# The third layer of a four-layer graph network: leaky step on ScalarE, rows in four buffers, whole-tile predicated copies

**Profiler page.** How to read it: one execution, slowest core, us unless ns; L and a number is a source line. 1 busy time by engine, 2 the same in 40 slices (tenths; PEclk the granted TensorE clock), 3 DMA queues, 4 the chain that set the end, 5 groups by cost and what they waited for, 6 DMA issues and landing times. The chain is left out here.

```text
span 1150.4 us, 21120 instructions
## 1 busy us (share of the span) xinstructions
PE 892.7 (78%) x6054; PEld 692.6 (60%) x6084; DVE 891.2 (77%) x2636; ACT 763.9 (66%) x1683; POOL 693.0 (60%) x996
## 2 busy tenths in 40 slices
PE   2588888888888888477777749898989898667775
PEld 1365555555555555256666637676777777556665
DVE  2678888888888887478888438889898987679993
ACT  1577777777777778187777437656666654288884
POOL 1346666666666668566565368676767674134543
PEclk9988888889888889689999869999999999789998
DMA  6544334444443420243232022121212120001111
GB/s 150 106 100 96 85 84 90 88 88 90 88 89 84 89 64 10 39 72 56 41 53 37 1 37 38 19 38 19 38 19 38 19 38 1 0 10 38 29 38 37
DMA packets 61506, 62.03 MB, mean 54 GB/s; under 512 B 7632, under 2 KB 48592, under 8 KB 61264
## 3 DMA queue, kind: packets, MB, share of 16 engines
q0 software_dynamic: 25344, 25.17, 15.3%
q1 hardware_dynamic: 36048, 35.52, 12.1%
HBM read 56.46 MB, written 4.19 MB: 53 GB/s over the span
## 5 line engine op out<-in xcount | busy, mean ns | idle before, releaser
L232 POOL TENSOR_SCALAR att_prob<-att_prob,att_rtotal 128x512 f32<-128x512 f32 x256 | 173.6, 696 | 112.1 <-DVE att_rtotal L300 112.1
L394 ACT ACTIVATE att_prob<-att_score,att_low 128x512 f32<-128x512 f32 x256 | 183.7, 720 | 72.7 <-DVE att_low L285 72.7
L285 DVE CUSTOM_DVE_ANT_0 att_score<-att_psS,att_away 128x512 f32<-128x512 f32 x256 | 170.1, 682 | 44.3 <-PE att_psS L479 26.7
L1034 DVE COPY_PREDICATED kinds_chosen<-kinds_is_kind,kinds_psS 128x256 f32<-128x256 uint16 x384 | 135.3, 439 | 37.9 <-PE kinds_psS L1159 36.4
L492 PE MATMUL att_psT<-all_kept,att_prob 128*128 128x128 f32 x1024 | 149.9, 291 | 16.5 <-ACT att_probT L401 14.0
L492 PEld LDWEIGHTS att_psT<-all_kept,att_prob 128*128 128x128 f32 x1024 | 126.7, 150 | 52.4 <-issue 34.5
L401 ACT ACTIVATE att_probT<-att_psT 128x512 f32<-128x512 f32 x192 | 111.2, 587 | 27.8 <-PE att_psO L506 16.3
L1157 PE MATMUL kinds_psS<-kinds_hhi,kinds_ahi 128*128 128x512 f32 x256 | 116.2, 454 | 3.2 <-DVE kinds_not_first L1066 1.7
L479 PE MATMUL att_psS<-att_ks,att_qs 96*128 96x512 f32 x256 | 95.1, 485 | 11.2 <-DMA att_ks<-att_klo 8.6
L1159 PE MATMUL kinds_psS<-kinds_hhi,kinds_alo 128*128 128x512 f32 x256 | 100.8, 394 | 0.0
L1158 PE MATMUL kinds_psS<-kinds_hlo,kinds_ahi 128*128 128x512 f32 x256 | 100.1, 391 | 0.0
(11 more groups left out here) (131 smaller groups left out, 2180.8 us busy)
## 6 DMA issues: line engine op xcount, KB each, us to landing
att_adj<-in_adj POOLq DMA_DIRECT2D x16, 512.0 KB, 5.7
att_qs<-att_qhi SPq DMA_DIRECT2D x128, 64.0 KB, 2.0
att_ks<-att_khi SPq DMA_DIRECT2D x128, 64.0 KB, 2.0
gat_adj<-in_adj POOLq DMA_DIRECT2D x16, 512.0 KB, 5.6
kinds_adj<-in_adj POOLq DMA_DIRECT2D x16, 512.0 KB, 5.6
all_x<-in_x SPq DMA_DIRECT2D x16, 256.0 KB, 3.0
att_qs<-att_qlo SPq DMA_DIRECT2D x64, 64.0 KB, 2.0
att_ks<-att_klo SPq DMA_DIRECT2D x64, 64.0 KB, 2.0
```

The source lines that it names most:

```text
L232: nc.gpsimd.tensor_scalar(pr, pr, rtotal[:, nt, hd:hd + 1], 1.0, ALU.mult, ALU.mult).then_inc(s["prob_ready"], 1)
L285: nc.vector.tensor_tensor_reduce(score[:, hd, :], psS[:, hd, :], away[:, b.par, nt * NODES:(nt + 1) * NODES], 1.0, FAR, ALU.add, ALU.min, ...
L394: nc.scalar.activation(prob[:, nt, hd, :], score[:, hd, :], ACT.Exp, bias=low[:, hd:hd + 1], scale=-1.0, accum_out=total[:, nt, hd:hd + 1] ...
L1034: nc.vector.copy_predicated(chosen[:, t % 2, halves[i]], is_kind[:, kind - 2, cols[i]], psS[:, kind - 1, halves[i]]).then_inc(s["score_tak ...
```

**Old kernel.**

- time, median of 3 runs: 1152.71 us
- the profiled execution's own time: 1152.19 us
- its span: 1150.4 us
- TensorE matmul busy in the span: 892.7 us (78%)
- VectorE: 891.2 us (77%)
- ScalarE: 763.9 us (66%)
- GpSimd: 693.0 us (60%)
- third layer's score products, first to last start: 686.5 to 985.2 us
- clock granted to TensorE, 700 to 988 us: 1.00

**Reference program.**

```python
h = jnp.maximum(_layernorm(x, axis=-1), 0.0)

def _leaky(x):
    return jnp.where(x >= 0, x, 0.2 * x)

def e_of(a):                                  # a0, a1, a2, a3: 128 factors each
    return _leaky(jnp.einsum('bid,bjd->bij', h * a[:, 0], h))
e0, e1, e2, e3 = (e_of(a0), e_of(a1), e_of(a2), e_of(a3))
alpha = jnp.where(adj == 1, e0, neg_inf)
alpha = jnp.where(adj == 2, e1, alpha)        # and 3 with e2, 4 with e3
alpha = jax.nn.sigmoid(alpha)
x = x + jnp.einsum('bij,bjd->bid', alpha, h) + bias
```

**Patch.** VectorE no longer computes the leaky step: ScalarE applies Prelu to the chosen scores, into alpha, and the sigmoid there in place. The copies of half a tile become copies of a whole tile. h_new and the copy from it to h are gone: the norm writes one of four buffers of h, from which both the transposes and the last product read. That product is issued in two halves, with the second tile's scores between them. The order of the work within a step changes on ScalarE and VectorE, and a step has four stages instead of five (the fifth had no work).

```diff
+    LAGS = 4
-        h_new = k.sb("h_new", [P, ROW])
-        h = k.sb("h", [P, 2, ROW])
+        h = k.sb("h", [P, 4, ROW])
-        leaky = k.sb("leaky", [P, 2, NODES])
...
         def _(pool):
                 if b0:
-                    norm.on_pool(nc, pool, b0, s["h_new_ready"], b0.n - 1)
+                    norm.on_pool(nc, pool, b0, s["h_ready"], b0.n - 1)
...
             def choose(b, t):
                 for kind in range(2, KINDS + 1):
-                    for i in range(2):
...
-                        nc.vector.copy_predicated(chosen[:, t % 2, halves[i]], is_kind[:, kind - 2, cols[i]],
-                                                  psS[:, kind - 1, halves[i]]).then_inc(s["score_taken"], 1)
-                dve.wait_ge(s["score_taken"], 6 * u + 6)
-                if due(u - 1):
-                    dve.wait_ge(s["alpha_ready"], u - 1)
-                nc.vector.scalar_tensor_tensor(out=leaky[:, t % 2, :], in0=chosen[:, t % 2, :], scalar=SLOPE,
-                                               in1=chosen[:, t % 2, :], op0=ALU.mult,
-                                               op1=ALU.max).then_inc(s["leaky_ready"], 1)
+                    dve.wait_ge(s["score_psum"], 4 * u + kind)
+                    if kind == 2:
+                        dve.wait_ge(s["first_taken"], u + 1)
+                    else:
+                        dve.wait_ge(s["score_taken"], 3 * u + kind - 2)
+                    nc.vector.copy_predicated(chosen[:, t % 2, :], is_kind[:, kind - 2, t * NODES:(t + 1) * NODES],
+                                              psS[:, kind - 1, :]).then_inc(s["score_taken"], 1)
...
             def step(found):                                   # VectorE
+                if b0:
+                    norm.moments_of(nc, dve, x_tiles(X, b0), b0)
                 if b2:
                     dve.wait_ge(s["kinds_ready"], b2.n + 1)
+                    choose(b2, 0)
                 if b0:
-                    norm.on_dve(nc, dve, x_tiles(X, b0), b0)
-                if b2:
-                    choose(b2, 0)
+                    norm.aggregates(nc, dve, b0)
                 if b2:
                     choose(b2, 1)
                 if b3:
+                    update(b3)
                 if b2:
                     choose(b2, 2)
+                if b1:
+                    first_mask(b1)
+                if b2:
                     choose(b2, 3)
                 if b1:
+                    kind_masks(b1)
...
             def gates(b, t):
-                act.wait_ge(s["leaky_ready"], 4 * b.n + t + 1)
+                u = 4 * b.n + t
+                act.wait_ge(s["score_taken"], 3 * u + 3)
-                nc.scalar.activation(alpha[:, b.par, t, :], leaky[:, t % 2, :], ACT.Sigmoid
+                nc.scalar.activation(alpha[:, b.par, t, :], chosen[:, t % 2, :], ACT.Prelu, alpha=SLOPE
+                                     ).then_inc(s["leaky_ready"], 1)
+                act.wait_ge(s["leaky_ready"], u + 1)
+                nc.scalar.activation(alpha[:, b.par, t, :], alpha[:, b.par, t, :], ACT.Sigmoid
                                      ).then_inc(s["alpha_ready"], 1)
...
             def step(found):                                   # ScalarE
+                if b1:
+                    rows_of(b1)                                # hT and hhi, copies of psH
                 if b2:
                     take_first(b2, 0)
                 if b1:
-                    ...                                        # hT, hhi, four ahi
+                    scaled_rows(b1, range(KINDS))              # four ahi
+                if b2:
+                    gates(b2, 0)
+                    take_first(b2, 1)
                 if b1:
                     codes_of(b1, 0)
                     codes_of(b1, 1)
                 if b2:
-                    take_first(b2, 1)
-                    gates(b2, 0)
-                if b1:
-                    act.wait_ge(s["h_new_ready"], b1.n + 1)
-                    nc.scalar.activation(h[:, b1.par, :], h_new[:], ACT.Copy).then_inc(s["h_ready"], 1)
-                if b2:
+                    gates(b2, 1)
                     take_first(b2, 2)
-                    gates(b2, 1)
+                if b0:
+                    if b0.n >= 4:
+                        act.wait_ge(s["pv_done"], b0.n - 3)
+                    norm.apply(nc, act, h[:, b0.n % 4, :], x_tiles(X, b0), b0, ACT.Relu).then_inc(s["h_ready"], 1)
                 if b1:
                     codes_of(b1, 2)
                     codes_of(b1, 3)
                 if b2:
+                    gates(b2, 2)
                     take_first(b2, 3)
-                    gates(b2, 2)
-                if b0:
-                    norm.apply(nc, act, h_new, x_tiles(X, b0), b0, ACT.Relu).then_inc(s["h_new_ready"], 1)
-                if b2:
                     gates(b2, 3)
...
             def step(found):                                   # TensorE
                 if b3:
-                    weigh(b3)
+                    weigh(b3, (0, 1))
                 if b2:
                     products(b2, 1)
+                if b3:
+                    weigh(b3, (2, 3))
+                if b2:
                     products(b2, 2)
```

More of the change, by code:

```diff
@@ L971, in layer2 @@
         adj_got = [k.sem(f"adj_got{i}") for i in range(2)]
-        names = ("first_taken h_new_ready adjT_psum adjT_ready not_first_ready kinds_ready h_ready hT_psum hT_ready hhi_ready hlo_ready "
-                 "ahi_ready haT_ready alo_ready score_psum score_taken leaky_ready alpha_ready pv_done xb_ready "
-                 "x_updated")
+        names = ("first_taken adjT_psum adjT_ready not_first_ready kinds_ready h_ready hT_psum hT_ready hhi_ready "
+                 "hlo_ready ahi_ready haT_ready alo_ready score_psum score_taken leaky_ready alpha_ready pv_done "
+                 "xb_ready x_updated")
         s = {n: k.sem(n) for n in names.split()}
@@ L980, in step @@
             def step(found):
-                b0, b1, b2, b3, b4 = found
+                b0, b1, b2, _ = found
                 if b0:
-                    norm.on_pool(nc, pool, b0, s["h_new_ready"], b0.n - 1)
-                if b0:
-                    if due(4 * (b0.n - 1)):
+                    norm.on_pool(nc, pool, b0, s["h_ready"], b0.n - 1)
+                    if b0.n >= 2:
                         pool.wait_ge(s["adjT_psum"], 4 * (b0.n - 1))
@@ L993, in step @@
                     pool.wait_ge(s["hhi_ready"], b1.n + 1)
+                    if b1.n >= 2:
+                        pool.wait_ge(s["score_psum"], 16 * (b1.n - 1))
                     nc.gpsimd.tensor_tensor(hlo[:, b1.par, :], hT[:], hhi[:, b1.par, :].bitcast(F32),
@@ L997, in step @@
                         u = 4 * b1.n + kd
-                        read = (u)
-                        if due(read):
-                            pool.wait_ge(s["alo_ready"], read)
+                        if u >= 1:
+                            pool.wait_ge(s["alo_ready"], u)
                         nc.gpsimd.tensor_scalar(haT[:], hT[:], w["a"][:, kd:kd + 1], 1.0, ALU.mult,
@@ L1008, in step @@
                 if b2:
-                    if due(b2.n):
+                    if b2.n >= 1:
                         pool.wait_ge(s["x_updated"], b2.n)
                     nc.gpsimd.tensor_tensor(xb[:], x_rows(X, b2), c["bias2"][:], ALU.add).then_inc(s["xb_ready"], 1)
-            over_steps(pool, step, 5)
+            over_steps(pool, step, LAGS)
         @block.vector
@@ L1019, in choose @@
                 u = 4 * b.n + t
-                halves = [slice(i * NODES // 2, (i + 1) * NODES // 2) for i in range(2)]
-                cols = [slice(t * NODES + i * NODES // 2, t * NODES + (i + 1) * NODES // 2) for i in range(2)]
                 for kind in range(2, KINDS + 1):
-                    for i in range(2):
[L1025 to L1033, removed]
-                        nc.vector.copy_predicated(chosen[:, t % 2, halves[i]], is_kind[:, kind - 2, cols[i]],
-                                                  psS[:, kind - 1, halves[i]]).then_inc(s["score_taken"], 1)
@@ new lines, in choose, with first_mask @@
+                    if kind == 2:
[4 more added lines that the diff above has]
+                                              psS[:, kind - 1, :]).then_inc(s["score_taken"], 1)
+            def first_mask(b):
+                dve.wait_ge(s["adjT_ready"], 4 * b.n + 4)
+                if b.n >= 2:
+                    dve.wait_ge(s["score_psum"], 16 * (b.n - 1))
+                nc.vector.tensor_scalar(not_first[:, b.par, :], codes[:, b.n * TILES * NODES:(b.n + 1) * TILES * NODES],
+                                        1.0, -BIG, ALU.not_equal, ALU.mult).then_inc(s["not_first_ready"], 1)
@@ new lines, in kind_masks, with update @@
+            def kind_masks(b):
+                dve.wait_ge(s["score_taken"], 12 * b.n)
+                for kind in range(2, KINDS + 1):
+                    last = nc.vector.tensor_scalar(is_kind[:, kind - 2, :],
```

(109 more changed lines are left out.)

**Forecast.** The serial loop between ScalarE and VectorE was to bound the third layer: four tiles, 16.6 us, plus row copies, 1.1, some 17.7 a step against 18.92; 1.2 less over about 15 steps saves 18 us, giving 1135 us, between 1122 and 1150.

**Effect.** The edit cost 0.9% of the run time.

The changed kernel takes 1160.38 us (median of 5 runs, 1159.53 to 1162.22), the kernel before 1150.47 in the same comparison: a ratio of 1.009, 95% interval 1.0079 to 1.0101. It is slower by about 0.9%, where 1135 us was predicted. (One run of the kernel before took 4391.33 us; the ratio leaves it out.)

A forecast was written before the change was run, and what follows sets the result against it.

The forecast's parts named there:

- the wait for the rows: Head of each third-layer step: TensorE's 1.59 us idle for ScalarE's normalised rows was to disappear.
- TensorE's own work: Third layer: TensorE's work without that idle time, about 17.3 us a step, was to fit below the new limit.
- Prelu needs no table load of its own: ScalarE: Prelu added beside the gate's Sigmoid was to cost no table load, which comes only with the exponential.
- the serial loop through ScalarE and VectorE: Third layer: first score, three copies, Prelu, Sigmoid, then next first score; the new limit, some 17.7 us a step.
- the sum: Third-layer step: four tiles at 4.16 us, 16.6, plus 1.1 for two row copies, some 17.7 us.
- three whole copies: VectorE, each tile: about 0.68 us each with small gaps, 2.16 in all, saving little over halves.
- the other terms of a tile: Each tile: first score 0.60 us, 0.14 until VectorE starts, and 0.63 twice on ScalarE for Prelu and Sigmoid.
- the end of the step: Between one step's last tile and the next's first: only two row copies, 1.1 us, added to the tiles.
- The way to a slower kernel: Third layer: loop waits, GpSimd's late low parts and VectorE's masks push the loop above 19 us a step, near 1158 us.
- the outcome with the largest chance: Whole kernel: time within 2% of the kernel before, chance 0.66.

**Why the prediction was wrong.**

The main cause of the outcome: the change removed the wait of 1.59 us a step that TensorE had for the normed rows, but its new order put two longer chains in its place. ScalarE gates a tile (Prelu and Sigmoid) before it takes the next tile's first score, which makes ScalarE and VectorE one serial loop, and VectorE aggregates the moments (for the norm's mean and variance) only behind the first tile's copies, which starts GpSimd later and lets it run into VectorE's masks, three comparisons of the codes a step. With these two orders put right and all else of the change kept, the kernel took 1123.24 us, against 1160.38 for the change as it was and about 1151 for the kernel before. Either one alone gave 13 us (1147.72 and 1147.39, with steps of 18.91 and 18.48 us), both 37 (a step of 17.23), since each left the other's chain as the limit.

Point by point:

- That the wait for the rows would go was right: TensorE's transposes no longer wait for the norm. With both orders put right the step was 17.23 us, close to the 17.3 that was taken for TensorE's own work, where it was 18.92 before.
- That Prelu needs no table load of its own was right: the table was loaded once in the layer, at the first Sigmoid (691.67 us, 1.28 us long), and Prelu and Sigmoid then alternated 64 times without another.
- That the new limit would be the serial loop through ScalarE and VectorE was right in mechanism, but not the whole of it: GpSimd's late start was not in the sum. Putting the leaky step back on VectorE made the kernel slower still (1192.17 us), so ScalarE's load was not the limit.
- The size of that loop was the step that failed, 19.4 us where 17.7 was summed, and with it the side on which the kernel ended. Two terms were too small. A tile was taken as 4.16 us and took 4.36: its three whole copies took 2.44 us, not 2.16, since each is 0.74 long, waits for the end of the one before and starts 0.85 after the start of that one (0.68 each, with small gaps, had been taken, from another operation of that shape). So whole copies did not save a little over halves, they cost 0.3 us a tile; the other terms of a tile were 0.1 us too large. Four tiles make 0.8 us of the 1.7. With the copies in halves again they took 2.10, and the kernel 1151.39.
- The other term is the end of the step, taken as a turn plus 1.1 us for ScalarE's two row copies. It took 6.38 us, 2.0 more than a turn, though the row copies themselves were 0.96. VectorE's masks and moments lie there as well, and were not in the sum: masks of 3.2 us and moments of 0.86, which end a microsecond after ScalarE's side. This makes 0.9 us a step. The masks took 1.9 in the kernel before, but that length held only because GpSimd stood idle at that moment: with the aggregates put back ahead of the first tile's copies they took 1.90 again, and the step fell by 0.92 us.
- The way to a slower kernel that the prediction named, waits in the loop with GpSimd's late parts and VectorE's masks at over 19 us a step and 1158 us, is what came (19.4 us and 1160). The prediction gave it no chance of its own, and the range, which ended at 1150, left it out. That the time stayed within 2%, the outcome with the largest chance, does not speak for the sum, since the kernel moved the other way. The sum left the masks out, though they stand in the same instruction stream as the copies that it counted.

The expected gain was therefore not eaten by the Prelu that ScalarE took over; it went into longer copies and masks and into the waits of the engines for each other. From the predicted 17.7 us a step to the measured 19.4, 0.8 went to the tiles' turns and 0.9 to the step's end. Two more of the runs show how such waits hide behind one another. With four moment operations moved out of the step's end, nothing was gained (1162.78 us), as GpSimd started later and the masks grew to 3.95 us. With the first score taken early but the aggregates late (1147.72 us), the masks grew to 4.24 us, and TensorE waited 1.51 us a step for GpSimd's last low part.

Not tried were the rows in four buffers without the rest, and the divided product alone; how the gain of 17.23 against 18.92 us splits between them stays open.

**What to carry to other kernels.**

When work moves between two engines, write down what each does in program order and follow one tile around: an instruction that waits for the other engine, placed ahead of the one that feeds it, makes the two serial, and then every microsecond on either counts although both look idle for more than a quarter of the time (in the changed kernel VectorE was busy for 201.84 and ScalarE for 193.60 of 275 us). Sum such a loop over a whole step, with all that stands in either stream between two turns, and not for a tile alone. And an operation's length in a trace is that of its neighbours too: before moving VectorE's or GpSimd's work, see which of their operations ran side by side and which will.

**What the runs showed of the hardware.**

- VectorE's masks (128x2048, bf16 to uint16) took 0.68 us each where GpSimd was idle, and up to 1.83 in the changed kernel. Over the layer's steady part one took 0.71 us on average in the kernel before, 1.10 in the changed one, 1.42 with the first score taken early, 0.69 with the aggregates ahead and 0.87 with both, although the instruction was the same. The Trainium skill, "SBUF — State Buffer", section "Who interferes with whom", states that VectorE's tensor_scalar in a two-port mode and GpSimd share one pair of ports, and that whichever issues first blocks the other for its whole instruction. The trace agrees: in the changed kernel all 28 masks of over 0.70 us end 0.55 us after the end of a GpSimd instruction, for example one that met a low part (GpSimd done at 821.33, the mask at 821.88) and the next, which met GpSimd's addition of the bias (823.02 and 823.57). GpSimd's instruction is lengthened too: that addition took 1.74 us, and 1.28 in the run with the aggregates ahead, where no mask met it.
- The leaky step on VectorE met GpSimd in the same way. In the kernel before, 31 of its 64 instructions took over 0.72 us, up to 2.43, and each of these ended 0.54 to 0.56 us after the end of a GpSimd instruction; the shortest took 0.69. So the change also freed VectorE of an operation that GpSimd's work stretched.
- The predicated copies, by contrast, kept their length wherever GpSimd stood: 0.71 to 0.76 us for 128x512 out of PSUM over all 192 of the changed kernel. A copy of half the size took 0.44, and halves that did not wait for their neighbour started 0.33 to 0.35 us apart, so six halves took 2.1 us and three dependent whole ones 2.44.
